# The channel mix moved inside both forms of the attention branch, with its row statistics rescheduled

### What does this kernel compute?

```python
x = x + attn(layernorm(x), Wq, bq, Wk, bk, Wv, bv)
x = x + ffn(layernorm(x), W_r, W_k, W_v, mu_r, mu_k)

def attn(h):            # b=4, n=4096, d=1024, g=8 heads of 128
    q, k, v = h @ Wq + bq, h @ Wk + bk, h @ Wv + bv      # as (b, n, g, 128)
    scores = einsum('bngh,bmgh->bnmg', q, k) / sqrt(1024)
    probs = softmax(scores, axis=-1)                     # over the 8 HEADS, not over m
    return einsum('bnmg,bmgh->bngh', probs, v)

def ffn(x):             # channel mix
    x_prev = x shifted down by one row, zero row first
    xr = mu_r * x + (1 - mu_r) * x_prev
    xk = mu_k * x + (1 - mu_k) * x_prev
    return sigmoid(xr @ W_r.T) * (square(relu(xk @ W_k.T)) @ W_v.T)
```

### What does the change do?

The whole channel mix becomes a function that is called for each form of the attention, so that VectorE and ScalarE have it inside both arms of the if/else; its arithmetic is the same. The statistics of tiles H, 0 and 1 are cut into two halves, each in its own batch (six batches in place of three), issued behind the first `scale` of the batch, and the small `nbias` operation that needs GpSimd's result follows a batch later. At the start of the channel mix, the second mix goes between the statistics of tiles 2 and 3, and the normalisation of tile 3 goes from the `k_u` loop to the first `r_u`.

```diff
+    def stats_half(src, slot, h, ready):
+        dst = bn12[:, slot * 12 + 6 * h:slot * 12 + 6 * h + 6]
+        return P.op("vector", ready, lambda e: e.bn_stats(dst, src[:, h * 512:h * 512 + 512]))
+
     def stats_ops(src, slot, ready, prev_use):
-        a, b = bn12[:, slot * 12:slot * 12 + 6], bn12[:, slot * 12 + 6:slot * 12 + 12]
-        P.op("vector", ready, lambda e: e.bn_stats(a, src[:, 0:512]))
-        tb = P.op("vector", [], lambda e: e.bn_stats(b, src[:, 512:1024]))
+        stats_half(src, slot, 0, ready)
+        return stats_end(src, slot, prev_use)
+
+    def stats_end(src, slot, prev_use):
+        tb = stats_half(src, slot, 1, [])
         ta = P.op("vector", [tb, prev_use], lambda e: e.bn_aggr(
...
     def ahead_stat(n):
-        for i, t in enumerate(("H", 0, 1)):
-            if n == NIT - 16 + 4 * i:
-                pre_stat(t)
-            if n == NIT - 15 + 4 * i:
-                nbias_op(t)
+        if n % 4 != 2 or n < NIT - 22:
+            return
+        i = (n - NIT + 22) // 4
+        t = ("H", 0, 1)[i // 2]
+        if i % 2 == 0:
+            stats_half(x1[xslot[t]], order[t], 0, [xl_tok[t]])
+            if i:
+                nbias_op(("H", 0)[i // 2 - 1])
+        else:
+            aggr2[t], rstd2[t] = stats_end(x1[xslot[t]], order[t], None)
...
-            ahead_stat(n)
             if j == 2 and 1 <= b <= NB:
                 scale(b - 1, 0)
+            if n < NIT:
+                ahead_stat(n)
             if j == 3 and n < NIT:
                 sum1(b, 1)
                 sum23(b)
+                if n == NIT - 1:
+                    nbias_op(1)
...
+    def channel_mix(st):
+        c_pe, e_last = st["c_pe"], st["e_act"][NIT - 1, 1]
...
-    st = attention(False)
+    channel_mix(attention(False))
...
-    attention(True)
+    channel_mix(attention(True))
...
-    for t in (2, 3):
-        pre_stat(t)
-        nbias_op(t)
-    mix(0, 16)
+        pre_stat(2)
+        mix(0, 16)
+        nbias_op(2)
+        pre_stat(3)
...
+                    if c == 0 and dj == 2:
+                        nbias_op(3)
...
-            if c == 0 and dj in (4, 6):
-                norm_act(dj // 2)
+                if c == 0 and dj == 6:
+                    norm_act(2)
...
+                if c == 0 and i == 0:
+                    norm_act(3)
```

More of the change, by code:

```diff
@@ L778, in attention, with pre_tr, pe, ap_bf16_cols @@
                     natural=natural, store_ctx=store_ctx, nat=nat, cx_out=cx_out)
+    def channel_mix(st):
+        c_pe, e_last = st["c_pe"], st["e_act"][NIT - 1, 1]
+        def pre_tr(t):
+            i = order[t]
+            tb = 2 if t == 1 else i % 2
+            def pe(e):
+                r = None
+                for j in range(8):
+                    r = e.transpose(bank16(tb)[:, j * 128:(j + 1) * 128], xn2[i % 3][:, j * 128:(j + 1) * 128], ident[:])
+                return r
+            tx_tok[t] = P.op("tensor", [nm_tok[t], ev_tok[tiles[i - 2]] if i > 2 else e_last], pe)
+            if t == "H":
+                ev_tok[t] = P.op("scalar", [tx_tok[t]], lambda e: e.activation(
+                    ap(pT[0], 0, [[256, 8]]), ap_bf16_cols(tb, 0), AF.Identity, scale=cvec[:, 32:33]))
+                pv_tok[0] = ev_tok[t]
+                return
+            c, tt = t // 2, t % 2
+            src = bank16(tb)
+            toks = [tx_tok[t], mix_tok.get(c - 2)]
+            P.op("scalar", toks, lambda e: e.activation(
+                ap(xT[c % 2], tt * 128, [[256, 8], [1, 128]]), src[:, 0:1024], AF.Copy))
+            n = 128 if tt == 0 else 127
+            ev_tok[t] = P.op("scalar", [], lambda e: e.activation(
+                ap(pT[c % 2], tt * 128 + 1, [[256, 8], [1, n]]),
+                src[:, 0:1024].rearrange("p (j n) -> p j n", j=8)[:, :, 0:n], AF.Copy))
+            if tt == 1 and c + 1 < 8:
+                ev_tok[t] = P.op("scalar", [mix_tok.get(c - 1)], lambda e: e.activation(
+                    ap(pT[(c + 1) % 2], 0, [[256, 8]]), ap_bf16_cols(tb, 127), AF.Copy))
+        def ap_bf16_cols(b, col):
+            return bank16(b)[:, 0:1024].rearrange("p (j n) -> p j n", j=8)[:, :, col]
+        def mix(c, col):
+            cp = c % 2
+            dst, units = (xk[cp], k_unit) if col == 24 else (xr[cp], r_unit)
+            if col == 24:
+                P.op("vector", [ev_tok[2 * c + 1], c_pe[NIT - 11, 1], mix_tok.get(c - 1)], lambda e: e.tensor_tensor(
+                    diff[:], xT[cp][:], pT[cp][:], op=OP.subtract))
+            td = ("v", P.count["v"]) if col == 24 else None
+            for cj in range(8):
+                s = slice(cj * 256, (cj + 1) * 256)
+                mix_tok[c, col] = P.op("vector", [td, units.get(c - 2)], lambda e, s=s, cj=cj:
+                                       e.scalar_tensor_tensor(dst[:, s], diff[:, s], cvec[:, col + cj:col + cj + 1],
+                                                              pT[cp][:, s], op0=OP.mult, op1=OP.add))
+            mix_tok[c] = mix_tok[c, col]
+        fbank = {}
+        frot = [0]
+        def ffn_bank():
+            b = 2 + frot[0] % 6
+            frot[0] += 1
+            return b
+        def k_u(c, dj):
+            b, cp = ffn_bank(), c % 2
+            def pe(e):
+                r = None
+                for cj in range(8):
+                    r = e.matmul(bank(b, 256), wkT[:, cj * D + dj * 128:cj * D + dj * 128 + 128],
+                                 xk[cp][:, cj * 256:(cj + 1) * 256], start=(cj == 0), stop=(cj == 7))
+                return r
+            k_unit[c] = P.op("tensor", [wf_load[0], mix_tok[c, 24], fbank[b]], pe)
+            n = c * 8 + dj
+            relu_tok[n] = P.op("scalar", [k_unit[c], sq_tok.get(n - 4)], lambda e: e.activation(
+                rl[n % 4][:], bank(b, 256), AF.Relu))
+            fbank[b] = relu_tok[n]
+        def k_sq(c, dj):
+            n, cp = c * 8 + dj, c % 2
+            sq_tok[n] = P.op("scalar", [relu_tok[n], v_unit.get(c - 2)], lambda e: e.activation(
+                kact[cp][:, dj * 256:(dj + 1) * 256], rl[n % 4][:], AF.Square))
+        def r_u(c, tt, dh):
+            b, cp, t = ffn_bank(), c % 2, 2 * c + tt
+            def pe(e):
+                r = None
+                for cj in range(8):
+                    r = e.matmul(bank(b), xr[cp][:, cj * 256 + tt * 128:cj * 256 + tt * 128 + 128],
+                                 wrT[:, cj * D + dh * 512:cj * D + dh * 512 + 512], start=(cj == 0), stop=(cj == 7))
+                return r
+            r_unit[c] = P.op("tensor", [wf_load[1], mix_tok[c, 16], fbank[b]], pe)
+            sig_tok[t, dh] = P.op("scalar", [r_unit[c], mul_tok.get((t - 2, dh))], lambda e: e.activation(
+                rsb[tt][:, dh * 512:(dh + 1) * 512], bank(b), AF.Sigmoid))
+            fbank[b] = sig_tok[t, dh]
+        def v_u(c, tt, dh):
+            b, cp, t = ffn_bank(), c % 2, 2 * c + tt
+            def pe(e):
+                r = None
+                for dj in range(8):
+                    r = e.matmul(bank(b), kact[cp][:, dj * 256 + tt * 128:dj * 256 + tt * 128 + 128],
+                                 wvT[:, dj * D + dh * 512:dj * D + dh * 512 + 512], start=(dj == 0), stop=(dj == 7))
+                return r
+            v_unit[c] = P.op("tensor", [wf_load[2], sq_tok[c * 8 + 7], fbank[b]], pe)
+            mul_tok[t, dh] = P.op("vector", [v_unit[c], sig_tok[t, dh], res_tok.get((t - 1, dh))], lambda e: e.tensor_tensor(
+                ft[dh][:], bank(b), rsb[tt][:, dh * 512:(dh + 1) * 512], op=OP.mult))
+            fbank[b] = mul_tok[t, dh]
+            if dh == 1:
+                xx = x1[xslot[t]]
+                res_tok[t, 0] = P.op("vector", [mul_tok[t, 0]], lambda e: e.tensor_tensor(
+                    xx[:, 0:512], xx[:, 0:512], ft[0][:], op=OP.add))
+                res_tok[t, 1] = fin_tok[t] = P.op("vector", [mul_tok[t, 1]], lambda e: e.tensor_tensor(
+                    xx[:, 512:1024], xx[:, 512:1024], ft[1][:], op=OP.add))
+                out_tok[t] = P.dma("sync", "d_out%d" % (t % 9), [fin_tok[t]], lambda e: e.dma_start(
+                    out_h.ap()[t * 128:(t + 1) * 128, :], xx[:]))
+        def context(i):
+            for hf in range(2):
+                st["ctx"](tail[i], hf)
+        last = NSL - 1
+        context(0)
+        pre_tr("H")
+        context(1)
+        pre_tr(0)
+        context(2)
+        pre_tr(1)
+        for i in range(3, LAG):
+            context(i)
+        for hf in range(2):
+            for q in range(2):
+                st["evacuate"](last, hf, q)
+        mix(0, 24)
+        load_wf(2, wvT, c_pe[8 * 32 + 23, 1])
+        for q in range(2):
+            st["turn"](last, q)
+            st["natural"](last, q)
+            st["store_ctx"](last, q)
+        fbank[2], fbank[3] = ev_tok[1], e_last
+        for b in range(4, 8):
+            fbank[b] = st["nat"][last, (b - 4) // 2]
+        for t in (4, 5, 6, 7):
+            load_tile(t)
+        pre_stat(2)
+        mix(0, 16)
+        nbias_op(2)
+        pre_stat(3)
+        for c in range(8):
```

(79 more changed lines are left out.)

### What did one profiled run look like?

One profiled execution on the slowest core, in us unless ns is written; L12 is line 12 of the kernel. 1 busy time (PEld: TensorE's weight loads), 2 busy tenths in 40 slices (PEclk: granted clock), 3 DMA queues, 4 the chain that ended last, 5 costly groups with the idle time before them and its releaser, 6 DMA issues.

```text
span 1218.9 us, 20672 instructions; the slowest of 8 cores (1212.9 to 1218.9 us)
## 1 busy us (share of the span) xinstructions
PE 1020.2 (84%) x7514; PEld 693.3 (57%) x7514; DVE 909.5 (75%) x932; ACT 871.6 (72%) x1135; POOL 72.7 (6%) x144
## 2 busy tenths in 40 slices
PE   3899999989987877787877877877788775899998
PEld 1444444444456666666666666666666654565654
DVE  4614644546479899989999999899999986667755
ACT  3472242233379999999999999999999986666662
POOL 1200000011000000000000000000000010110000
PEclk9899999989999999999999999999999988999999
DMA  9391121233000222202213023220220554232201
GB/s 282 103 309 53 69 87 35 81 110 97 1 9 10 56 45 60 40 10 65 40 55 49 10 56 49 56 40 11 63 41 1 120 167 139 49 121 70 105 35 69
DMA packets 34500, 87.48 MB, mean 72 GB/s; under 512 B 16460, under 2 KB 16588, under 8 KB 33232
## 3 DMA queue, kind: packets, MB, share of 16 engines
q1 hardware_dynamic: 31040, 71.45, 19.0%
q0 software_dynamic: 3360, 14.70, 7.6%
HBM read 70.40 MB, written 36.73 MB: 88 GB/s over the span
## 4 chain that ended last, share of the span: by engine, by line
PE 68%; ACT 12%; issue 9%; DVE 6%; DMA 2%; SPq 1%; POOL 1%; DVEq 0%; ACTq 0%; POOLq 0%
PE ps L591 18%; PE ps L342 17%; PE ps L656 15%; ACT eg L605 6%; PE ps L901 5%; PE ps L915 5%; ACT rr L639 4%; PE ps L881 4%; DVE cx L687 2%; PE ps L680 1%; PE ps L356 1%; PE ps L561 1%; DMA kst<-wq 1%; DMA kst<-wk 1%; PE ps L281 1%
## 5 line engine op out<-in xcount | busy, mean ns | idle before, releaser
L605 ACT ACTIVATE eg<-ps 128x912 bf16<-128x912 f32 x576 | 510.8, 929 | 34.0 <-PE ps L591 33.4
L591 PE MATMUL ps<-qsl,kT 128*128 128x228 bf16 x2304 | 327.6, 266 | 112.4 <-ACT eg L605 111.8
L656 PE MATMUL ps<-eg,vN 128*128 128x228 bf16 x2304 | 322.7, 265 | 19.6 <-DVE cx L687 16.3
L591 PEld LDWEIGHTS ps<-qsl,kT 128*128 128x128 bf16 x2304 | 197.0, 98 | 199.2 <-issue 173.8
L645 DVE TENSOR_TENSOR eg<-eg,rr 128x3648 bf16<-128x3648 bf16 x144 | 295.4, 2052 | 7.0 <-ACT rr L639 7.0
L656 PEld LDWEIGHTS ps<-eg,vN 128*128 128x128 bf16 x2304 | 226.5, 99 | 31.5 <-issue 24.4
L619 DVE TENSOR_TENSOR d<-eg 128x1824 bf16<-128x1824 bf16 x144 | 159.0, 1104 | 34.0 <-ACT eg L605 32.7
L342 PE MATMUL ps<-xnT,wk 128*128 128x512 bf16 x448 | 103.3, 389 | 1.9 <-ACT xnT L285 1.3
L342 PE MATMUL ps<-wv,xnT 128*128 128x512 bf16 x448 | 99.3, 379 | 1.9 <-ACT wv L219 1.9
L316 DVE TENSOR_TENSOR vN<-ps,bvb 128x512 bf16<-128x512 f32 x56 | 37.0, 683 | 75.5 <-PE ps L342 75.5
L298 ACT ACTIVATE kT<-ps,cvecsb 128x512 bf16<-128x512 f32 x64 | 43.3, 687 | 67.4 <-PE ps L342 54.4
(11 more groups left out here) (73 smaller groups left out, 892.4 us busy)
## 6 DMA issues: line engine op xcount, KB each, us to landing
xt<-x SPq DMA_DIRECT2D x26, 512.0 KB, 3.4
x<-x1d SPq DMA_DIRECT2D x17, 512.0 KB, 6.5
x1d<-x SPq DMA_DIRECT2D x9, 912.0 KB, 8.8
x1d<-cx POOLq DMA_DIRECT2D x18, 456.0 KB, 7.0
out<-x SPq DMA_DIRECT2D x16, 512.0 KB, 3.1
qd<-qst SPq DMA_DIRECT2D x5, 1024.0 KB, 3.9
kst<-wk SPq DMA_DIRECT2D x8, 512.0 KB, 12.6
kst<-wq SPq DMA_DIRECT2D x8, 512.0 KB, 16.6
```

The lines of the kernel that those rows point to most:

```text
L591: r = e.matmul(ps[:, (g // 2) * 512 + (g % 2) * W:(g // 2) * 512 + (g % 2) * W + W], kT[:, k * D + g * 128:k * D + g * 128 + 128], qsl[sl ...
L605: e_act[n, hf] = P.op("scalar", [tok, free], lambda e: e.activation(dst, src, AF.Exp, scale=1.0 / 32.0))
L656: r = e.matmul(ps[:, o:o + W], vN[:, k * D + g * 128:k * D + g * 128 + 128], src[:, (n % 2) * GW + g * W:(n % 2) * GW + (g + 1) * W], star ...
```

### How long did it take before?

| | before |
|---|---|
| median of 3 runs | 1220.53 us |
| the profiled execution: its time, its span | 1220.43 us, 1218.9 us |
| TensorE busy, VectorE busy, ScalarE busy | 84%, 75%, 72% of the span |
| end of the last attention matmul (L656), core 0 | 1024.56 us |
| 1018.5 to 1026.0 us: DMA share, GB/s | 0.98, 277 |
| 1046.3 to 1062.8 us: TensorE busy, granted clock | 16.50 of 16.50 us, 0.90 |
| 1062.8 to 1218.9 us: TensorE busy, granted clock | 150.96 of 156.10 us, 0.99 |
| last VectorE instruction of the kernel (L926) | 1215.21 us, takes 0.68 us |

### Did it help?

New time over old: 0.9909, so faster.

The kernel took 1210.55 us as the median of 6 runs (1207.61 at best) against 1220.32 us before; the ratio is 0.9909 (95% interval 0.9894 to 0.9925), a gain of 1220.3 x 0.0091 = 11.1 us. Forecast were 1208 us, 1203 to 1214. In two of the six runs, and on some cores in most of the later ones, those of the kernel before among them, the granted clock was lower than elsewhere, so the ratio leaves those two out and the experiments are compared by the mean span of the cores that were granted 0.97 or more. That mean is 1203.8 us after (40 core spans) and 1215.3 us before (100 core spans beside the first four experiments; 1215.6 us from 47 beside the last two, 1215.4 us in the profiled execution).

A forecast was written before the change was run, and what follows sets the result against it. The prediction took TensorE as held up, where the change acts, by the two branching engines. Its terms, 6.7 + 4.9 + 2.3 - 1.5 = 12.4 us gained, gave 1208 us, range 1203 to 1214.

The forecast's parts named there:

- the one forecast first: Attention's end to first k_u: channel mix inside the arms removes ScalarE's 7.28 us stand; first k_u about 6.7 us earlier.
- That the idle stretch is the jump: End of ScalarE's arm: the 7.28 us before the table load are the price of jumping over the other arm.
- What the prediction set against itself: ScalarE's 7.28 us are code loading behind transfers and stay; first r_u waits; end jump adds 4 us; 1224 us, slower 0.04.
- The size of that term, 6.7 us: Last context to first k_u: TensorE waits 8.03 us for the copied context; inside the arm it starts about 6.7 us earlier.
- The second mix, 3.1 us of waiting and 1.8 for a slow first r_u: First r_u: mix ready before the k_u end, saving the 3.09 us wait and 3.53 against 1.73 us; 4.9 us together.
- The halves, 2.3 us: Attention batches: three whole-tile statistics cost 5.3 us, six halves about 0.5 us each; a gain of about 2.3 us.
- The jump at the end, charged at 1.5 us: Kernel's end: VectorE leaves its arm near the last store, so the jump comes there; costs 1.5 us, up to 4.
- "Behind that TensorE only moves": After the first r_u: TensorE is nearly gapless and only moves, with no gain or loss counted there.

The follow-up runs named there:

- the first four experiments: Channel mix alone inside the arms, 1210.4 us mean span; kernel after with whole-tile statistics, 1206.2; kernel before without safe arm, 1209.4; kernel before with five later loads, 1235.27 us run.
- the last two: Kernel before with statistics and second mix changed, channel mix behind the if/else, 1213.68 us; kernel after with tile 1's normalisation behind the last reciprocal, ratio 0.9901.

### Why was the prediction right?

The k_u, r_u and v_u are TensorE's matmul groups of the channel mix, in this order in each chunk; the turn is its transposing of the last context just ahead of the first k_u.

The main cause of the gain is the one forecast first. Before, ScalarE stood 4.8 to 7.3 us at the end of its arm because it had to jump over the other arm to the channel mix, and the code there had to be fetched while data transfers kept the DMA engines busy (0.98 on core 0). With the channel mix alone moved into the arms, the mean core span fell from 1215.3 to 1210.4 us; with that move left out and the rest of the change kept, it was 1209.2 us, 5.4 above the kernel after.

- **That the idle stretch is the jump: shown.** With the other arm left out of the kernel before, the table load followed the last reciprocal within 0.02 us on all 8 cores, and the kernel took 1214.54 us. What the prediction set against itself, that the stretch is code loading held up by the transfers and stays, was half right. The stretch is code loading and the transfers hold it up: with five loads of the kernel before issued later it was 1.5 to 1.7 us on every core. The packets of the DMA queue q14, whose kind is instructions, give the two parts: on every core of both kernels ScalarE went on 1.5 to 1.8 us behind the start of the first such packet, and that packet came 3.2 to 5.6 us behind the last reciprocal before, and within 0.05 us of its end with the loads issued later. But the stretch goes with the jump, transfers or not: inside the arm ScalarE did not stand. The DMA view by queue (packets, MB, share of 16 engines) shows core 0. Before, in the 7.3 us of the stretch:

```profile
q1 hardware_dynamic: 809, 1.99, 97.6%
q8 instruction: 1, 0.02, 0.8%
q14 instruction: 2, 0.02, 0.5%
```

  and after, from 1012 to 1019 us, over the same place in the program:

```profile
q1 hardware_dynamic: 865, 2.65, 97.2%
q8 instruction: 1, 0.02, 1.0%
```

  The transfers are as dense and ScalarE does not stand. Before, the two packets of q14 fell between 1024 and 1025 us, and ScalarE went on at 1025.83; after, none falls into these 7 us, and the next two, at 1019.04 and 1020.29 us, come while ScalarE runs on. The Trainium skill ("Runtime: NRT & Kernel Launch", section "Instruction fetch mechanics") says that a taken branch whose target is outside the current two pages "forces a DMA fetch of the target page before execution can continue"; the trace agrees, and adds what it costs here: 1.6 us with a free path, 4.8 to 7.3 us behind transfers of 277 GB/s on core 0.
- **The size of that term, 6.7 us: right by luck.** From the last context to the first k_u the 8 cores gained 6.5 us, from 9.88 to 3.38. The forecast took the 8.03 us that TensorE stood ahead of the turn on core 0, the slowest, less 1.3 us for the copy. On the mean of the cores it stood 6.4 us, and 1.6 after: 4.8 us gained. The other 1.7 us were not forecast: the turn itself, for which the prediction took 3.59 us as the price, fell to 1.93. On core 0 it ran at a granted clock of 0.52 behind the 8.03 us of standing and at 1.00 behind 1.62 us; all 8 cores had it slow before (3.59 to 3.64 us). A wait read too large and a gain overlooked cancelled.
- **The second mix, 3.1 us of waiting and 1.8 for a slow first r_u: the first right, the second mis-sized.** The wait is gone (10.33 to 7.04 us from k_u to r_u, 3.3 us). On core 0 that was the 3.09 us of the wait; on the other seven the wait was 2.1 to 2.5 us and the k_u ahead of it took 7.74 to 8.21 us in place of 7.15. With the channel mix alone moved into the arms, k_u took 7.15 us everywhere and the wait was 3.3 to 3.5. The 1.8 us for a slow first r_u were read from one core, the slowest; only 2 of the 8 were slow there, and the mean gain was 0.4. Two kernels with the move and the old statistics, one with the old order around the second mix and one with the new, differ by 4.2 us of mean span.
- **The halves, 2.3 us: right in sum, wrong in both parts.** The forecast was 5.3 us for three whole tiles less 3.0 for six halves. The six last batches gained 3.9 us on the mean, since an ordinary batch takes 8.9 us (on core 0 before, from the sum at 943.83 to that at 952.74) and not the 9.2 of an average that held a longer one: a batch with a whole tile took 11.0 us, so a whole tile cost 2.1 us in place of 1.8, 6.2 for the three, and the 4.0 us gained on core 0 leave 2.2 us for the six halves. But the run-out, from the end of the last scores to that of the last context, grew from 12.8 to 14.4 us (counted from the last sum, by 1.2 us), which was not forecast: the last half comes two iterations before the end and its bias behind the last sums, so that ScalarE's normalisation of that tile, 1.24 us, came to stand between the last sums and the last logarithm. The idle 1.93 us ahead of it were mostly time in which the logarithm had no sum to work on either. With the whole tiles put back the run-out was 12.8 us on every core and the kernel 2.4 us slower in mean span. Moving that normalisation behind the last reciprocal did not mend it: TensorE then stood 3.52 us for it, and the run-out was 15.2 to 15.4 us.
- **The jump at the end, charged at 1.5 us: no sign of it.** VectorE's last instruction ended 3.0 us before the end of the span both before (1215.89 of 1218.9) and after (1198.37 of 1201.4), and the time of the execution exceeded its longest span by 1.5 us before and 1.6 after. If the jump takes time there, it is hidden behind the last store.
- **"Behind that TensorE only moves": 1.0 us off.** From the second chunk's k_u to the end the cores took 157.3 us where they took 156.3, by a wait of 0.8 to 1.0 us ahead of the second chunk's r_u. It takes the move and the new order together: with the move alone the stretch was 156.3 us, with the statistics and the order alone 156.3, with the move and the new order but the old statistics 157.3. As the trace has it, the move brings the table load of 1.28 us ahead of the first sigmoid, and the new order puts the normalisation of tile 3, 1.23 us, right behind that sigmoid, ahead of the copies that the next mix waits for; that it is these two was not tried by itself.

By the forecast's own terms: 6.7 + 4.9 + 2.3 - 1.5 = 12.4 us. Measured, in mean span: 6.5 + 3.7 + 2.4 + 0 us, less 1.1 for what lies behind the first chunk's v_u, is 11.5 us, and 11.1 us on the slowest core. The errors were small and partly cancelled, in the first term above all.

### What carries over to other kernels?

Where an engine leaves one arm of an if/else and common code follows, look for an idle stretch that nothing released, and read the DMA share beside it: the jump's price here was 5.7 us on the mean of the cores while large loads ran, and 1.6 without them. Read it on all cores: the slowest one showed 7.3. Putting the common tail into both arms moves the jump to the end of the program, where here it cost nothing that shows; leaving the loads out of that moment helps too, as long as no engine needs them early in its list. When a small operation must wait for another engine's result, put independent work between the two, and check the last one of a series: here it had nothing behind it to hide in, and 1.2 of the 3.9 us gained were lost there.

### What did the runs show of the hardware?

- A jump over the other arm cost ScalarE 1.5 to 1.7 us with nearly no transfers (DMA share 0.05 to 0.07), and 4.8 to 7.3 us with the DMA engines 0.98 busy on core 0; behind the move, with the transfers as dense, it did not stand at all. The difference lies ahead of the first instruction packet, 3.2 to 5.6 us against none; from that packet on it took 1.5 to 1.8 us in both. With every part of the change but the move, the jump cost 4.4 to 6.5 us, 1.6 to 2.1 of them from that packet on.
- The table load comes by itself behind a conditional block, 1.28 us, even where the tables in use would have done: inside the arm the same copies ran without one. The Trainium skill ("ScalarE: Activation LUTs", section "What ACT_TABLE_LOAD costs") gives 1283 ns for the load, and the rows agree.
- A wait of TensorE can cost more than its length. On core 0 the turn took 3.59 us behind 8.03 us of standing, in place of 1.93 behind 1.62, and the first r_u took 3.53 us behind 3.09, where the next chunk's took 1.73; both slow ones ran at a mean granted clock of 0.52 (near the lower of its two levels, 1.2 of 2.4 GHz). The slow turn came on all 8 cores, the slow r_u on two of them. The length of the wait does not tell the cores apart there: core 7 had the slow one behind 2.54 us, and with the channel mix alone moved into the arms three cores stood 3.3 us and had no slow one.
